# At most two result transfers under way: GpSimd waits for the landing of the last but one before it sends a tile

## The chip, the cores and the metric

The kernel runs on one core of a Trainium2 chip, in one launch. The metric is the time of one execution on the device, in microseconds, as the median of several runs; lower is better. The profile is one more execution, recorded by the hardware.

The engines of the core are TensorE (PE in the profile, with its weight loads as PEld), VectorE (DVE), ScalarE (ACT), GpSimd (POOL) and SyncE (SP). Each runs its own list of instructions in order and they meet at semaphores. SyncE, ScalarE and GpSimd can issue DMA transfers, which run on 16 DMA engines. In the profile q1 is the queue of the transfers that SyncE issues (hardware_dynamic) and q0 that of GpSimd's (software_dynamic).

## The reference

The input is x, 4 x 1024 rows of 256 numbers, with a context of 4 x 77 rows. Two blocks are added to x:

1. An alignment block: distances between context rows and normalised x rows, the cheapest monotone path through each distance table by dynamic programming, a walk back along it, and each context row added to the x rows that the path pairs it with.
2. A mixture of experts. For each of the 4096 rows (tokens) a gate picks 2 of 16 experts:

```
h   = silu(xf @ We1[e] + be1[e]) * (xf @ We3[e] + be3[e])
yo  = h @ We2[e] + be2[e]
y   = sum over the token's two experts of weight * yo
z   = silu(xf @ ws1 + bs1) * (xf @ ws3 + bs3) @ ws2 + bs2
x   = x + y + z
```

`We1` and `We3` are 256 x 128 for each expert, `We2` is 128 x 256. All is float32.

## The kernel before

The alignment block and the gate take the first 240 us or so. The gate gives each token two rows in a table `slot_rows` in memory, one in the segment of each of its experts; GpSimd scatters the normalised tokens there, 64 indirect transfers at line 706. The table is then read as tiles of 128 rows, each of one expert. There are at most `SLOT_TILES` = 79 such tiles for any routing; the tiles beyond those that a routing needs are spare and hold filling rows, whose target index lies beyond the end of `results`.

The expert loop runs a software pipeline over the 79 tiles, on all engines, eight tiles to a pass. For tile q:

- SyncE loads its rows into `xs` (eight buffers).
- TensorE turns them (L1277), ScalarE copies the turned tile (`xsT`, L945) and half of the expert's weights (`w_now`, L942), DVE copies the other half (L1882).
- TensorE makes both hidden halves, eight matmuls (L1287), and raises `h_done`. ScalarE takes the silu (L952), DVE the product (`hgT`, L1894).
- TensorE multiplies by the second weights (L1297), DVE adds the bias into a buffer `ys` (L1874; eight buffers, `ys_near` and `ys_far`) and raises `y_read`. DVE also writes the column of target rows `idx` (L1888; eight columns).
- GpSimd sends the tile (`send`, L722): an indirect DMA scatters the 128 rows of `ys` to their places in `results`. Each of the eight buffers has its own semaphore, `res_out[u]`, raised by 16 when the scatter has landed.

A send waits for `y_read` of its tile and for `h_done` of the third tile after it. It does not wait for any earlier send. Those who wait for a landing are DVE, which writes `idx` and `ys` of tile q only when send q - 8 has landed; SyncE, which waits for the landings of all tiles that hold real rows before it loads `results` back (L581, L584); ScalarE, which waits for the last landings of `res_out[4]` to `res_out[7]` ahead of the silu of group 7, whose output lies where `ys_far` was; and SyncE at the very end.

The tail: SyncE loads `results` in eight parts of 1024 KB (`back`), ScalarE scales them by the gate's weights (`scale_rows`, L963), DVE adds them to x (`combine`, L1908, L1912), while TensorE makes the last two groups of the shared expert z; SyncE writes x out (L594, L597).

Of the kernel before, what the change touches and what calls it, by code (L numbers as in the profile page):

```python
# [34 lines left out]
SLOT_TILES = (2 * TOK + E * (P - 1)) // P  # L35
# [20 lines left out]
def build(nc, x, ctx, gate_w, gate_b, we1, be1, we2, be2, we3, be3, ws1, bs1, ws2, bs2, ws3, bs3, out):  # L56
# [6 lines left out]
    def sem(name):  # L63
        return nc.alloc_semaphore(name)
# [206 lines left out]
    def ys(u):  # L271
        return (ys_near, ys_far)[u % 8 // 4][:, u % 4, :]
# [20 lines left out]
    def head(i, c):  # L293
        return isinstance(i, int) and 8 * i + c < 0
# [138 lines left out]
    res_out = [sem(f"res_out{i}") for i in range(8)]  # L433
# [48 lines left out]
    with nc.Block() as block:  # L482
# [120 lines left out]
        def _(pool):  # L603
# [113 lines left out]
            def send(i, u):  # L717
                pool.wait_ge(y_read, 8 * i + u + 1)
                if not isinstance(i, int) or 8 * i + u + 4 <= SLOT_TILES:
                    pool.wait_ge(h_done, 8 * i + u + 4)  # L720
                pool.sem_inc(passed, 1)
                pool.indirect_dma_start(  # L722
                    out=results, out_offset=bass.IndirectOffsetOnAxis(ap=idx[:, u:u + 1], axis=0),
                    in_=ys(u), in_offset=None, bounds_check=DUMP - 1,
                    oob_is_err=False).then_inc(res_out[u], 16)

            with pool.Fori(0, SLOT_TILES // 8) as i:
                for u in range(8):
                    send(i, u)
            for u in range(SLOT_TILES % 8):  # L730
                send(SLOT_TILES // 8, u)
# [582 lines left out]
        def _(dve):  # L1314
# [152 lines left out]
            for t in range(NT):  # L1467
                for part, (lo, _) in enumerate(PARTS):
                    if t == lo:
                        dve.wait_ge(cst_ready, part + 1)  # L1470
                if t + 2 == split_row:
                    dve.wait_ge(ctx_picked, PICK)
                start(dve.tensor_tensor(M[:, t, 1:W], R[:, t, 0:CW], R[:, t, 1:W], ALU.min))

                dve.tensor_tensor(F[:, t, 1:W], R[:, t, 0:CW], R[:, t, 1:W], ALU.is_le)
                settle()
                start(dve.tensor_tensor_scan(R[:, t + 1, :], M[:, t, :], cst[:, t, :], BIG,
                                             ALU.min, ALU.add))
                if t:
                    left_wins(t - 1)  # L1480
                settle()
                if t + 1 < NT:
                    dve.stream_shuffle(M[:, t + 1, 0:1], R[:, t + 1, CW:W], onward)
                if t == 0:
                    link(dve.memset(R[:, 1, 0:1], BIG))
# [485 lines left out]
```

## Time and profile before

| | |
|---|---|
| time, median of 3 runs | 391.34 us (389.91 to 395.83) |
| span of the profiled execution, first to last instruction | 421.1 us |
| the profiled execution's own time | not given beside the span |
| mean granted clock of TensorE in it | 0.882 of full speed |
| TensorE busy | 346.8 us, 82% |
| DVE busy | 294.6 us, 70% |
| ScalarE busy | 212.7 us, 51% |
| GpSimd busy | 160.9 us, 38% |
| sends (L722) | 40 of `ys_near`, 39.4 us; 39 of `ys_far`, 38.4 us |
| queue q0 | 6864 packets, 16.86 MB, 11.4% of 16 engines |
| queue q1 | 41679 packets, 46.30 MB, 36.6% of 16 engines |

Busy time of an engine is what it spent on its own work; waits, branches and the issuing of DMAs by SyncE and ScalarE are not in it. A send counts as GpSimd's work for as long as GpSimd prepares the transfer; the transfer itself comes after. "Issue" as the end of a wait means that the profile shows nothing that the engine waited for.

### The profile page before, as it was taken

How to read it: one execution, taken by the hardware profiler on the slowest of the kernel's cores; microseconds unless marked ns; L12 is line 12 of the kernel's file. 1: busy time of each engine (PE TensorE's matmuls, PEld its weight loads, DVE VectorE, ACT ScalarE, POOL GpSimd, SP SyncE). 2: the span in 40 equal slices, each digit the busy share in tenths (PEclk: the TensorE clock that was granted, in tenths of full speed). 3: DMA queues.
4: the chain of work that ended last, by engine and by line, in shares of the span. 5: the costliest groups of instructions: out<-in, count | busy, mean ns of one | idle time of the engine just before them, and what ended most of it. 6: DMA issues, size and time to landing. Idle time of an engine off the chain costs nothing.

```text
span 421.1 us, 10587 instructions
## 1 busy us (share of the span) xinstructions
PE 346.8 (82%) x2767; PEld 262.8 (62%) x2768; DVE 294.6 (70%) x1318; ACT 212.7 (51%) x586; POOL 160.9 (38%) x195
## 2 busy tenths in 40 slices
PE   5890499992079696996999889989999999999995
PEld 4680498991045343544455478877888888787564
DVE  3869898999917876586884335575657566656986
ACT  3576356753007867566511145454645455543790
POOL 8300010000000275575676724555555555456100
PEclk9996555555579998899999969999999999999999
DMA  8800689881220022222256844445444444434997
GB/s 257 246 11 25 181 250 299 196 210 49 63 53 5 26 90 77 76 102 75 98 192 205 271 127 130 149 143 153 139 152 133 137 125 130 130 126 174 412 385 253
DMA packets 48804, 63.74 MB, mean 151 GB/s; under 512 B 10550, under 2 KB 40572, under 8 KB 47743
## 3 DMA queue, kind: packets, MB, share of 16 engines
q1 hardware_dynamic: 41679, 46.30, 36.6%
q0 software_dynamic: 6864, 16.86, 11.4%
q8 instruction: 18, 0.29, 0.3%
q10 hardware_dynamic: 224, 0.12, 0.1%
q14 instruction: 19, 0.16, 0.1%
HBM read 34.94 MB, written 30.28 MB: 155 GB/s over the span
## 4 chain that ended last, share of the span: by engine, by line
PE 38%; DVE 22%; ACT 11%; POOL 9%; issue 8%; DMA 6%; another core or an unknown queue 4%; ACTq 1%; DVEq 0%; SPq 0%; POOLq 0%
POOL slot_rows L706 9%; PE psT L1297 7%; PE psT L1287 7%; PE psC L1287 6%; PE psD L1277 6%; ACT back L963 3%; DVE V L1552 2%; DMA back<-results 2%; DMA xk<-in_x 2%; PE psD L1074 2%; DVE mask L1546 1%; DVE A L1558 1%; DVE A L1559 1%; PE psT L1067 1%
## 5 line engine op out<-in xcount | busy, mean ns | idle before, releaser
L706 POOL DMA_INDIRECT slot_rows<-stage,slot x64 | 62.8, 982 | 42.0 <-issue 15.3
L1176 PE MATMUL psT<-x2T,sw 128*128 128x512 f32 x128 | 58.8, 603 | 0.0
L1297 PE MATMUL psT<-w,hgT 128*128 x158 | 50.0, 398 | 6.6 <-issue 3.1
L722 POOL DMA_INDIRECT results<-ys_near,idx x40 | 39.4, 986 | 40.0 <-PE psC L1287 23.5
L722 POOL DMA_INDIRECT results<-ys_far,idx x39 | 38.4, 985 | 30.0 <-PE psC L1287 12.8
L945 ACT ACTIVATE xsT<-psD 128x256 f32<-128x256 f32 x79 | 30.0, 380 | 28.6 <-PE psD L1277 24.0
L1287 PE MATMUL psT<-xsT,w_now 128*128 128x128 f32 x320 | 44.2, 283 | 0.0
L1287 PE MATMUL psC<-xsT,w_now 128*128 128x128 f32 x312 | 41.3, 275 | 0.0
L1287 PEld LDWEIGHTS psT<-xsT,w_now 128*128 128x128 f32 x320 | 40.6, 199 | 0.2
L1176 PEld LDWEIGHTS psT<-x2T,sw 128*128 128x128 f32 x128 | 23.4, 191 | 23.8 <-issue 23.4
L1287 PEld LDWEIGHTS psC<-xsT,w_now 128*128 128x128 f32 x312 | 38.0, 192 | 0.1
L942 ACT ACTIVATE w_now<-w 128x256 f32 x79 | 33.1, 419 | 6.0 <-issue 5.5
L1277 PE MATMUL psD<-ident,xs 128*128 128x128 f32 x158 | 31.9, 285 | 5.0 <-DMA xs<-slot_rows 3.0
L1882 DVE COPY w_now<-w 128x256 f32 x79 | 25.3, 323 | 10.5 <-issue 9.0
L1277 PEld LDWEIGHTS psD<-ident,xs 128*128 128x128 f32 x158 | 21.8, 146 | 16.4 <-ACT xsT L945 4.9
L1297 PEld LDWEIGHTS psT<-w,hgT 128*128 128x128 f32 x158 | 23.8, 190 | 12.0 <-issue 11.7
L1894 DVE SCALAR_TENSOR_TENSOR hgT<-psT,w,sg 128x128 f32<-128x128 f32 x40 | 14.0, 349 | 20.6 <-ACT sg L952 16.9
L1074 PEld LDWEIGHTS psD<-gwT,xT 128*128 128x128 f32 x128 | 28.1, 333 | 0.0
L678 POOL IOTA tile_no<- 128x79 f32 x1 | 0.2, 216 | 72.3 <-PE psT L1117 72.3
L952 ACT ACTIVATE sg<-psT,w 128x128 f32<-128x128 f32 x40 | 14.8, 371 | 25.6 <-PE psT L1287 12.4
L1074 PE MATMUL psD<-gwT,xT 128*128 128x16 f32 x128 | 27.4, 366 | 0.0
L884 ACT ACTIVATE silu<-psT,sb 128x512 f32<-128x512 f32 x16 | 10.9, 685 | 28.1 <-remote 12.7
(319 smaller groups left out, 754.8 us busy)
## 6 DMA issues: line engine op xcount, KB each, us to landing
xs<-slot_rows SPq DMA_DIRECT2D x79, 129.0 KB
back<-results SPq DMA_DIRECT2D x8, 1024.0 KB, 13.1
slot_rows<-fill SPq DMA_DIRECT2D x32, 129.0 KB, 4.5
xk<-in_x SPq DMA_DIRECT2D x4, 1024.0 KB, 10.6
out<-xk SPq DMA_DIRECT2D x7, 512.0 KB, 9.2
w<-in_L_ffn_We SPq DMA_DIRECT2D x1, 2048.0 KB, 12.7
b<-in_L_ffn_be SPq DMA_DIRECT2D x1, 2048.0 KB
slot_rows<-stage,slot POOLq DMA_INDIRECT x64
```

The lines of the kernel that those rows point to most:

```text
L706: pool.indirect_dma_start(out=slot_rows, out_offset=bass.IndirectOffsetOnAxis(ap=slot[:, w, T:T + 1], axis=0), in_=stage[:, T, :], in_offs ...
L722: pool.indirect_dma_start(out=results, out_offset=bass.IndirectOffsetOnAxis(ap=idx[:, u:u + 1], axis=0), in_=ys(u), in_offset=None, bounds ...
L942: act.activation(w_now[:, (c + 2) % 4, 1, :], w13f[:, bass.ds(E * WD + e, 2 * I)], ACT.Copy).then_inc(w_act, 1)
L945: act.activation(xsT[:, (c + 2) % 4, :, :].rearrange("p c t -> p (c t)"), psX[c % 2], ACT.Copy).then_inc(xT_copied, 1)
L952: act.activation(sg[:, c % 2, :], psH[c % 4][:, 0:P], ACT.Silu, bias=w13f[:, bass.ds(e + D, 1)]).then_inc(silu_done, 1)
L1074: mm = pe.matmul(psL[:, 4 * n + k, :], xT[:, n % 2, c, k, :], gwT[:, c, :], start=(c == 0), stop=(c == KC - 1))
L1176: mm = pe.matmul(psT[m][w][:, :, :].rearrange("p a b -> p (a b)"), (sw1, sw3)[w][:, c, m * P:(m + 1) * P], x2T[:, g, c, :], start=(c == 0) ...
L1277: mm = pe.transpose(psX[r % 2][:, k * P:(k + 1) * P], xs[:, r % 8, k * P:(k + 1) * P], ident[:, :])
L1287: mm = pe.matmul(psH[c % 4][:, lo:lo + P], w_now[:, c % 4, k, lo:lo + I], xsT[:, c % 4, k, :], start=(k == 0), stop=(k == KC - 1))
L1297: pe.matmul(psY[c % 2], hgT[:, (c - 2) % 4, :], w2f[:, bass.ds(e, D)], start=True, stop=True).then_inc(y_done, 1)
L1882: dve.tensor_copy(w_now[:, (c + 2) % 4, 0, :], w13f[:, bass.ds(e, 2 * I)]).then_inc(w_dve, 1)
L1894: dve.scalar_tensor_tensor(out=hgT[:, c % 4, :], in0=psH[c % 4][:, P:2 * P], scalar=w13f[:, bass.ds(e + D + 1, 1)], in1=sg[:, c % 2, :], o ...
```

## The change

In `send`, GpSimd gets a third wait: before send q it waits until send q - 2 has landed, on that send's own `res_out`. The first two sends of all have no such predecessor. For the test of that to be made when the program is built, the first eight sends are taken out of the loop and written out ahead of it; the loop then runs from pass 1 and the seven sends after the loop stay as they were.

```diff
                 pool.wait_ge(y_read, 8 * i + u + 1)
                 if not isinstance(i, int) or 8 * i + u + 4 <= SLOT_TILES:
                     pool.wait_ge(h_done, 8 * i + u + 4)
+                if not head(i, u - 2):
+                    pool.wait_ge(res_out[(u - 2) % 8], 16 * (i + (u - 2) // 8 + 1))
                 pool.sem_inc(passed, 1)
                 pool.indirect_dma_start(
                     out=results, out_offset=bass.IndirectOffsetOnAxis(ap=idx[:, u:u + 1], axis=0),
                     in_=ys(u), in_offset=None, bounds_check=DUMP - 1,
                     oob_is_err=False).then_inc(res_out[u], 16)
 
-            with pool.Fori(0, SLOT_TILES // 8) as i:
+            for u in range(8):
+                send(0, u)
+            with pool.Fori(1, SLOT_TILES // 8) as i:
                 for u in range(8):
                     send(i, u)
             for u in range(SLOT_TILES % 8):
```

`head(i, c)` is true where i is a plain number and 8 i + c is negative, that is for tiles before the first.

## Rows read from the trace of the kernel before

**Rows 1.** Stretches: us, busy of PE, PEld, DVE, ACT, POOL, clock, DMA share, GB/s.

```profile
253.50:387.30 133.80, 125.21 (x897) 109.45 (x896) 83.94 (x301) 69.64 (x221) 73.94 (x76) 1.00 0.44 135
384.50:421.00 36.50, 31.16 (x116) 19.32 (x114) 28.09 (x46) 18.84 (x46) 5.88 (x6) 1.00 0.91 345
```

**Rows 2.** Line 722: ns min/median/max, first and last start; idle before (us, times).

```profile
L722 POOL DMA_INDIRECT results<-ys_near,idx x40: 979/980/1087, 253.6 to 387.3; - x40
L722 POOL DMA_INDIRECT results<-ys_far,idx x39: 979/980/1050, 260.3 to 391.2; - x39
...
  PE psC L1287: 36.3, 18
  issue: 18.1, 45
```

**Rows 3.** Chain of waits around the last real send: start, us, what.

```profile
381.59 0.03 POOLq L722
...
382.33 2.10 DMA results<-ys_near,idx
...
384.45 0.33 SPq L584
...
384.83 7.11 DMA back<-results
```

**Rows 4.** The same chain from 375 to 421 us, shares by line.

```profile
by line: ACT back L963 25.6%; DMA back<-results 15.4%; issue 10.9%; DVE xk L1912 6.5%; ACT silu L884 5.2%; DMA results<-ys_near,idx 4.6%; DVE xk L1908 3.9%; PE psC L1287 3.2%; POOL results L722 3.1%; DVE xk L1924 2.8%; PE psT L1297 2.2%; PE
```

**Rows 5.** GpSimd in order of time: start, us, instruction, idle before and releaser.

```profile
316.37 0.98 POOL L722 DMA_INDIRECT results<-ys_near,idx  x1 [0.45 <-issue]
318.33 0.98 POOL L722 DMA_INDIRECT results<-ys_far,idx  x1 [0.98 <-PE psT L1287]
319.62 0.98 POOL L722 DMA_INDIRECT results<-ys_far,idx  x1 [0.31 <-PE psT L1287]
320.90 0.98 POOL L722 DMA_INDIRECT results<-ys_far,idx  x1 [0.30 <-issue]
323.71 0.98 POOL L722 DMA_INDIRECT results<-ys_far,idx  x1 [1.82 <-PE psC L1287]
325.25 0.98 POOL L722 DMA_INDIRECT results<-ys_near,idx  x1 [0.57 <-issue]
326.54 0.98 POOL L722 DMA_INDIRECT results<-ys_near,idx  x1 [0.30 <-issue]
```

**Rows 6.** Chain of waits at the last scatter of tokens.

```profile
238.49 2.83 DMA slot_rows<-stage,slot
```

**Rows 7.** DVE in order of time: the last `idx`.

```profile
385.76 0.21 DVE L1888 SCALAR_TENSOR_TENSOR idx<-xs,rowf 128x1 int32<-128x1 f32 x1
```

**Rows 8.** GpSimd in order of time: sends 70, 73 and 78.

```profile
379.25 0.98 POOL L722 DMA_INDIRECT results<-ys_far,idx  x1 [1.48 <-PE psC L1287]
...
384.62 0.98 POOL L722 DMA_INDIRECT results<-ys_near,idx  x1 [1.32 <-PE psT L1287]
...
391.15 0.98 POOL L722 DMA_INDIRECT results<-ys_far,idx  x1 [0.30 <-issue]
```

**Rows 9.** DMA queues, 381.3 to 382.25 us: packets, MB, share of 16 engines.

```profile
q8 instruction: 1, 0.02, 6.4%
```

**Rows 10.** DMA packets from 382.3 to 382.4 us, by size.

```profile
DMA packets 9, 0.03 MB, mean 328 GB/s; under 512 B 1, under 2 KB 1, under 8 KB 9
```

**Rows 11.** DMA queues, 396.7 to 396.8 us.

```profile
q0 software_dynamic: 1, 0.00, 0.6%
```

**Rows 12.** DMA queues, 396.8 to 400 us: the one row there.

```profile
q1 hardware_dynamic: 182, 1.36, 100.5%
```

**Rows 13.** ScalarE in order of time: silu of group 7.

```profile
402.72 0.69 ACT L884 ACTIVATE silu<-psT,sb 128x512 f32<-128x512 f32 x1
```

**Rows 14.** Groups of instructions: busy us, mean ns, idle before.

```profile
L1882 DVE COPY w_now<-w 128x256 f32 x79 | 25.3, 323 | 10.5 <-issue 9.0 <-PE psC L1287 1.3
```

**Rows 15.** DMA queues, 388.8 to 396.8 us.

```profile
q0 software_dynamic: 288, 0.00, 2.5%
```

## The prediction, made before the change was timed

> **What bounds the kernel now.** I read the table of stretches first. The expert loop, from the first send at 253.5 us to 387.3 us, takes 133.8 us of the 421.1 us span, and TensorE is busy for 125.21 of them, 94%, at a granted clock of 1.00, the upper level, 2.4 GHz [rows 1]. GpSimd is busy 73.94 us there. So TensorE sets the pace of the loop. GpSimd's one job in the loop is a send per tile, and its view of line 722 says what it waits for: TensorE's h_done, 18 times on psC for 36.3 us, while the 45 gaps put down to "issue" come to 18.1 us, 0.4 us each [rows 2]. 79 sends start between 253.6 and 391.2 us [rows 2]: 137.6 / 78 = 1.76 us a tile.
>
> The tail is different. The chain of waits goes through sends 71 and 72, numbered from 0, to the landing of 72, and only then SyncE issues the first load of `back` [rows 3]. Send 72 is thus the last with real rows, and 73 to 78 are the six spare tiles, whose rows all lie beyond the bound. From 384.5 us the DMA engines are 91% busy [rows 1], and ScalarE carries the rest: `back` at L963 is 25.6% of the chain from 375 us on [rows 4].
>
> **The change, part by part.**
>
> *The price of a satisfied wait.* Back to back, two sends start 1.28 us apart: 0.98 us of work and 0.30 between [rows 5]. The sequencer prepares the next send while the present one runs, and its instructions are short: the MOVE of send 72 takes 0.03 us on the chain [rows 3]. 77 more waits at an estimated 0.08 us (two or three such instructions each) are 6 us on an engine that idles 133.8 - 73.9 = 60 us in the loop [rows 1]. I cost it at nothing; without that cover it would cost the 6 us.
>
> *The first eight sends taken out of the loop.* One pass and one jump back less. The start of a pass costs 0.57 us of gap against 0.30 [rows 5], so one jump is worth 0.27 us, under GpSimd's idle time. Nothing either way.
>
> *The wait itself.* No view lists when a send lands, but the chain does for one: 72 starts at 382.33 and lands 2.10 us later [rows 3]. The other end is a scatter of the same queue into `slot_rows`, 2.83 us [rows 6]. I take 2.10 for the steady loop, as it is the same instruction. A wait must also end some time before the send can start: from the MOVE behind it to the start the chain shows 381.59 to 382.33, 0.74 us [rows 3], and with the end of the wait itself I estimate 0.8. So a send can't start sooner than 2.10 + 0.8 = 2.9 us behind the last but one. In the stretch from 316.37 to 326.54 us the distances of a send from the last but one are 3.25, 2.57, 4.09, 4.35 and 2.83 us [rows 5]. Two of five are too short, by 0.33 and 0.07 us; at that rate some 30 of 79 sends move, none by more than about 0.4 us. The next gap on TensorE, 1.82 us before the send at 323.71 [rows 5], takes the delay in.
>
> Who could feel a late send? Behind it on GpSimd stand only later sends. DVE waits for the send eight tiles back before it writes `idx` and `ys`. The tightest case is the last: `idx` of tile 78 is written at 385.76 us [rows 7] and send 70 started at 379.25 [rows 8]; even with a landing 3.1 us later that leaves 3.4 us. So the steady loop pays nothing.
>
> *Send 72.* It waits for 70, which started at 379.25 [rows 8]. Of 70 the last small packet, its semaphore's, is still to come at 382.3 [rows 10], after an instruction fetch had held a DMA engine since 381.3 [rows 9]. So 70 lands at about 382.35, and 72 can start at 382.35 + 0.8 = 383.15 instead of 382.33: **+0.82 us**, handed on one to one to the loads of `back`. Had 70 landed in 2.10 us, this would be nothing; with 2.83 us, +0.55. I take 0.82, since the row is of this very send.
>
> *The six spare sends.* They run beside the loads. 78 starts at 391.15 us [rows 8], a packet of the software queue is still there at 396.7 to 396.8 [rows 11], and none from 396.8 to 400 [rows 12]: 5.6 us to land. With two under way, 75 starts 5.6 + 0.8 us behind the start of 73 at 384.62 [rows 8], at 391.0, and 77 at 397.4. 74 starts at 386.05 (0.8 behind the landing of 72, now 385.25), 76 at 392.45 and 78 at 398.85. It lands at 404.45 us; the DMA engines are full until 400 at the least [rows 12]. ScalarE waits for exactly these landings (res_out 4 to 7) before the silu of group 7, which starts at 402.72 us now [rows 13], 403.54 with the loads later. Before, that wait had 6 us to spare; now it would end last, by **+0.91 us**. At 2.10 us for each landing it would be nothing; at 6.1 us, 1.5 us more, 2.4 us. I take the value of the row. ScalarE leads the chain of the tail [rows 4], so I count it in full.
>
> Sum: 0 in the loop, 0.82 + 0.91 = 1.7 us in the tail, with ends of 0 and 0.82 + 2.4 = 3.2. The profiled span of 421.1 us is 29.8 above the median of 391.3 us, and the profile does not say which stretch is shorter in the timed runs. If all shrink alike, by 7%, the pace is 1.64 us a tile, and two tiles, 3.28 us, still exceed 2.9. I carry the difference over as it is: 391.3 + 1.7 = **393.0 us**.
>
> **A rule that speaks against the loop's part.** While GpSimd writes a send's descriptors, DVE copies weights at L1882, 323 ns a copy, one per tile [rows 14]. All 79 sends take 979 to 1087 ns, median 980 [rows 2]: a copy costs a send 0.11 us at the most. If each landing came later by a whole copy, 2.42 us, the two-send cycle would be 3.22 us, 1.61 a tile, still under 1.76. The Trainium skill, page "SBUF — State Buffer", section "A bandwidth-pool intuition that's wrong (but worth ruling out)", says that a VectorE copy locks GpSimd out of a shared port while descriptors are due, so that a software-generated DMA of about 620 ns takes about 3100 ns. By that page the landing would be an estimated 2.5 us later, 2.7 us a tile and some 74 us more in all. The trace's narrow spread of send times speaks against it.
>
> **The rivals.**
>
> *No cost at all (0.30).* Send 70 or its counterpart lands in 2.1 us, because the instruction fetch falls elsewhere with the new code of GpSimd, and the spare sends land before ScalarE asks. For it: rows 9 show one fetch on one engine. Against: the loads fill the engines whatever GpSimd does. Time: 391.3 us.
>
> *The wait paces the loop, slower (0.10).* GpSimd sends two tiles per landing plus 0.8 us, so it becomes the bound once a landing takes more than 2 x 1.76 - 0.8 = 2.72 us on average. For it: the `slot_rows` scatter's 2.83 us [rows 6], and that the loads of `xs` share the engines. Against: 2.10 us for send 72, which however ran with no load beside it. At 2.83 us a send comes every 1.815 us, 0.055 late per tile, 4.0 us by send 72, all of it on the tail: with the spare sends' 0.9, 391.3 + 4.9 = 396.2 us. At send 70's 3.1 us the pace is 1.95 and the price 0.19 x 72 = 13.7 us: 405 us. The lock of DVE on GpSimd is a harsher form of it (0.02), by the rows no more than 0.3 us a landing and then 393.0 us again; the larger figure stands on the page alone.
>
> *A gain (0.06).* The spare sends get out of the way of the first loads. Their packets hold 2.5% of the engines from 388.8 to 396.8 us [rows 15]; of the 7.1 us for which the chain stands on the first load [rows 3] that is 0.2 us. 391.1 us.
>
> *The wait is passed without effect (0.02)*, were its count one landing too low; the formula gives 16 for send 2 and 16 i for the first of pass i, as the words say. 391.3 us.
>
> **How the numbers follow.** The forecast has 0.50. The range holds forecast, no cost, the gain and the milder half of the pacing: from the free case less the 1.4 us by which the fastest run before lies under the median, 389.9, rounded down to 389.5, to 396.2 us, and 1.3 us for the scatter of the runs, 397.5. A measurement of this kernel tells about 2% from no change: its three runs span 389.91 to 395.83 us. Over 399.2 us lie the harsher half of the pacing, 0.05, and 0.02 for its form with DVE, 0.07; under 383.5 us nothing that I can name, 0.02 kept; within, 0.91.
>
> **What would show it.** In the loop: GpSimd's sends never closer than about 2.9 us to the last but one, the pace still 1.76 us a tile, and TensorE still 94% busy. At the end: the real last send about 0.8 us later against TensorE's last matmul, spare sends in pairs some 6.4 us apart, and the silu of group 7 on ScalarE ended by a landing of `results`. I am wrong if DVE is seen waiting for `results` in the loop, if the pace of the loop leaves 1.76 us, or if landings in the loop are found well above 2.7 us.

## The result, and the profile after

The changed kernel takes 416.07 us, median of 4 runs (412.2 to 417.77), against 390.62 us before (4 runs, 389.64 to 395.83). The ratio is 1.058, with a 95% interval of 1.052 to 1.064: slower by 20 to 25 us. The forecast was 393.0 us, with a range to 397.5.

The profile of the changed kernel spans 416.0 us, as its timed runs do. The 421.1 us of the first profile of the kernel before does not fit its timed runs of 390 us; a second profile of that kernel (the first experiment, called the control below) spans 387.6 us, and from here on the changed kernel is compared with that one.

The page's part on the chain that ended last, of the changed kernel:

```profile
PE 35%; DMA 25%; DVE 21%; ACT 8%; issue 7%; POOL 2%; ACTq 1%; POOLq 0%; SPq 0%; DVEq 0%
DMA results<-ys_far,idx 11%; DMA results<-ys_near,idx 10%; PE psT L1180 8%; PE psT L1301 4%; PE psT L1291 4%; PE psC L1291 3%; DVE V L1556 2%; PE psC L1202 2%; PE psD L1281 2%; POOL slot_rows L706 2%; DMA xk<-in_x 2%; PE psD L1151 2%; PE psD L1078 2%; DVE mask L1550 1%; DVE A L1562 1%
```

The landings of `results` are 21% of the chain. The view of the sends (L724 now; the lines are two to four further down than before) names who waited for whom, in us and times:

```profile
L724 POOL DMA_INDIRECT results<-ys_near,idx x40: 979/980/1040, 243.6 to 381.1; - x40
L724 POOL DMA_INDIRECT results<-ys_far,idx x39: 977/979/1746, 250.2 to 390.1; - x39
...
  DVE idx L1892: 23.9, 42
  POOL results L724: 14.5, 8
```

The prediction named one sight that would refute it: DVE waiting for `results` in the loop. Here it is, 42 times of 79. DVE's own view of the writing of `idx` (L1892) says the same from its side; in the first trace that line waited for no landing:

```profile
  DMA results<-ys_near,idx: 12.1, 22
  DMA results<-ys_far,idx: 11.8, 20
```

GpSimd in order of time shows the new rhythm, to be held against [rows 5]:

```profile
312.82 0.98 POOL L724 DMA_INDIRECT results<-ys_far,idx  x1 [0.88 <-PE psT L1291]
314.28 0.98 POOL L724 DMA_INDIRECT results<-ys_far,idx  x1 [0.48 <-issue]
316.64 0.98 POOL L724 DMA_INDIRECT results<-ys_near,idx  x1 [1.38 <-DMA results<-ys_far,idx]
317.96 0.98 POOL L724 DMA_INDIRECT results<-ys_near,idx  x1 [0.34 <-issue]
319.91 0.98 POOL L724 DMA_INDIRECT results<-ys_near,idx  x1 [0.97 <-PE psT L1291]
```

Distances to the last but one are 3.82, 3.68 and 3.27 us, where before a send could follow at 2.57. The "PE" behind some of these gaps is not to be trusted: a wait for several semaphores has one name. The chain of waits splits one such distance:

```profile
314.28 2.85 DMA results<-ys_far,idx
...
317.16 0.09 POOL results L724
...
317.96 1.95 DMA results<-ys_near,idx
```

The send of 314.28 lands at 317.13, 2.85 us later, and the next but one starts at 317.96, 0.83 us after the landing. 2.85 + 0.83 = 3.68 us for two sends, 1.84 a tile. Over the whole loop it is (372.78 - 243.56) / 72 = 1.795 us a tile, from the first send to send 72, the last with real rows.

The semaphore events of this trace show the same for nearly every send: of sends 2 to 72, 60 start 0.83 to 0.94 us after the landing of the last but one, and 10 more start 1.28 us after the send just before them, which is GpSimd's own back-to-back distance.

### The profile page after: what moved, and what is told of

It reads as the page before. It is cut to its first block, busy times and chain, and to the rows that moved or that the text cites. A ratio compares the mean times of both kernels' runs of the same rounds, so it can differ in the third digit from the quotient of the medians.

```text
span 416.0 us, 10600 instructions
## 1 busy us (share of the span) xinstructions
PE 344.4 (83%) x2767; PEld 264.4 (64%) x2768; DVE 298.0 (72%) x1318; ACT 216.7 (52%) x586; POOL 161.4 (39%) x195
## 4 chain that ended last, share of the span: by engine, by line
PE 35%; DMA 25%; DVE 21%; ACT 8%; issue 7%; POOL 2%; ACTq 1%; POOLq 0%; SPq 0%; DVEq 0%
DMA results<-ys_far,idx 11%; DMA results<-ys_near,idx 10%; PE psT L1180 8%; PE psT L1301 4%; PE psT L1291 4%; PE psC L1291 3%; DVE V L1556 2%; PE psC L1202 2%; PE psD L1281 2%; POOL slot_rows L706 2%; DMA xk<-in_x 2%; PE psD L1151 2%; PE psD L1078 2%; DVE mask L1550 1%; DVE A L1562 1%
## 5 line engine op out<-in xcount | busy, mean ns | idle before, releaser
L724 POOL DMA_INDIRECT results<-ys_near,idx x40 | 39.3, 983 | 44.7 <-PE psC L1291 16.4
L724 POOL DMA_INDIRECT results<-ys_far,idx x39 | 39.8, 1020 | 34.6 <-issue 16.3
L1291 PE MATMUL psT<-xsT,w_now 128*128 128x128 f32 x320 | 43.8, 281 | 0.0
L1291 PE MATMUL psC<-xsT,w_now 128*128 128x128 f32 x312 | 42.3, 279 | 0.0
L1180 PEld LDWEIGHTS psT<-x2T,sw 128*128 128x128 f32 x128 | 23.1, 190 | 27.5 <-issue 22.0
L1291 PEld LDWEIGHTS psC<-xsT,w_now 128*128 128x128 f32 x312 | 38.9, 195 | 0.3
L1892 DVE SCALAR_TENSOR_TENSOR idx<-xs,rowf 128x1 int32<-128x1 f32 x79 | 17.0, 216 | 24.8 <-DMA results<-ys_near,idx 12.1
L1281 PE MATMUL psD<-ident,xs 128*128 128x128 f32 x158 | 30.9, 278 | 2.3 <-DMA xs<-slot_rows 2.2
```

Of the source, the lines that this page charges most:

```text
L724: pool.indirect_dma_start(out=results, out_offset=bass.IndirectOffsetOnAxis(ap=idx[:, u:u + 1], axis=0), in_=ys(u), in_offset=None, bounds ...
L1180: mm = pe.matmul(psT[m][w][:, :, :].rearrange("p a b -> p (a b)"), (sw1, sw3)[w][:, c, m * P:(m + 1) * P], x2T[:, g, c, :], start=(c == 0) ...
L1281: mm = pe.transpose(psX[r % 2][:, k * P:(k + 1) * P], xs[:, r % 8, k * P:(k + 1) * P], ident[:, :])
L1291: mm = pe.matmul(psH[c % 4][:, lo:lo + P], w_now[:, c % 4, k, lo:lo + I], xsT[:, c % 4, k, :], start=(k == 0), stop=(k == KC - 1))
L1892: dve.scalar_tensor_tensor(out=idx[:, c % 8:c % 8 + 1], in0=xs[:, c % 8, D + 1:ROW], scalar=rowf[:, bass.ds(q, 1)], in1=xs[:, c % 8, D:D + 1],
```

## The experiments

The theory after the result, the **rate theory**: with two transfers under way GpSimd sends two tiles per landing plus restart, about 3.6 us, and that paces the loop, as DVE soon stands behind it for lack of a free buffer; a smaller part lies in the tail, where ScalarE waits for the spare sends. Its rivals: the loss sits in the tail alone; or in the instructions and the layout of GpSimd's code; or in a fixed cost per send. The edits shown below are to the changed kernel, unless a run is said to be of the kernel before.

**The kernel before, once more, with a profile.**

> The kernel before, unchanged, for a profile of an execution near its timed 390.6 us. Rate theory (the wait lets GpSimd send two tiles per landing plus about 1.2 us, so it paces the loop): without the wait the loop must run clearly faster than the changed kernel's 1.79 us a tile, at 1.5 to 1.6, so that 72 tiles give 15 to 20 us of the 25 us lost. Tail theory (the loss sits with the six spare sends and ScalarE's wait for them): the loop runs at about 1.76 us a tile here too, as in the first profile of the kernel before, and the 25 us lie behind send 72.

Measured: 389.62 us, span 387.6 us. Here are the view of its sends and a stretch from the first send to send 72 (columns as in [rows 1]), followed by the same stretch of the changed kernel:

```profile
L722 POOL DMA_INDIRECT results<-ys_near,idx x40: 977/978/1032, 237.4 to 353.0; - x40
L722 POOL DMA_INDIRECT results<-ys_far,idx x39: 978/978/1152, 243.6 to 356.9; - x39
...
  issue: 35.4, 70
...
DMA to landing us min/median/max: 2.1/2.4/6.4
```

```profile
237.42:348.68 111.26, 111.26 (x866) 104.01 (x866) 79.75 (x289) 70.91 (x217) 70.61 (x73) 1.00 0.51 156
```

```profile
243.56:372.78 129.22, 122.70 (x894) 110.86 (x893) 86.34 (x300) 74.22 (x220) 70.80 (x73) 0.99 0.45 134
```

The loop of the kernel before runs at 111.26 / 72 = 1.545 us a tile, and TensorE is busy for all of it; the first trace, at (382.33 - 253.59) / 72 = 1.79, was not how this kernel usually runs. With the change the same stretch takes 129.22 us, 18.0 us more. Behind the start of send 72 the control has 387.6 - 348.7 = 38.9 us left and the changed kernel 416.0 - 372.8 = 43.2 us: 4.3 us more. The last 6.1 us of the 28.4 between the two spans lie ahead of the first send (237.42 against 243.56 us); the last experiment returns to them.

The landing, where this view holds it, is 2.4 us in the median, not 2.10. The view holds 20 landings, all of two of the eight buffers. Taken for all 73 sends with real rows, each up to the last recorded event of its semaphore, landings are 2.5 us in the median, 2.6 in the mean and at most 4.5; in the changed kernel they are 2.5, 2.7 and at most 4.3. So the cap hardly changes the landing; it makes GpSimd wait for it.

What was different in the first trace? One sign is in the register instructions ahead of DVE's L1874 (ns, min/median/max; the first trace, then this one):

```profile
L1874 DVEq FUSED_REGOPS  x79: 7/46/705, 251.9 to 387.6; - x79
```

```profile
L1874 DVEq FUSED_REGOPS  x79: 46/46/53, 235.7 to 354.3; - x79
```

Single such instructions took up to 0.7 us there. Why they did in that one execution stays open.

**The written-out sends alone.**

```diff
-                if not head(i, u - 2):
-                    pool.wait_ge(res_out[(u - 2) % 8], 16 * (i + (u - 2) // 8 + 1))
```

> The first eight sends written out ahead of the loop, without the new wait. Rate theory and tail theory: 390.6 us within 1%. Code theory (the other layout of GpSimd's code and its fetches cost the time): most of the 25 us, so over 405 us.

Measured: 391.48 us, ratio to the kernel before 0.999, interval 0.996 to 1.002. The code theory falls.

**The same instructions with a wait that is always met.**

```diff
-                if not head(i, u - 2):
-                    pool.wait_ge(res_out[(u - 2) % 8], 16 * (i + (u - 2) // 8 + 1))
+                if not head(i, u - 8):
+                    pool.wait_ge(res_out[u], 16 * i)
```

> The changed kernel with the wait turned to send q - 8, which DVE has already waited for: the same instructions, a wait that is always met. Rate theory and tail theory: 390.6 us within 1%. Instruction theory (a further register wait on GpSimd in each send costs some tenths of a us in series): 79 times 0.1 to 0.3 us, 398 to 414 us.

Measured: 391.39 us, ratio 0.999, interval 0.995 to 1.003. A third register wait in 71 of the 79 sends costs nothing that can be measured; the instruction theory falls with it.

**Three under way.**

```diff
-                if not head(i, u - 2):
-                    pool.wait_ge(res_out[(u - 2) % 8], 16 * (i + (u - 2) // 8 + 1))
+                if not head(i, u - 3):
+                    pool.wait_ge(res_out[(u - 3) % 8], 16 * (i + (u - 3) // 8 + 1))
```

> The wait turned to send q - 3, so three transfers may be under way. Rate theory: the cycle of 2.35 + 1.18 us now carries three sends, 1.18 us a tile, under the 1.28 us at which GpSimd sends back to back, so the loop pays nothing; the spare sends land in two trips of 5 to 6 us instead of three, so 0 to 3 us in the tail: 390 to 394 us. Tail theory: half of the 25 us stay, about 403 us.

Measured: 391.25 us, ratio 1.000, interval 0.996 to 1.003, and a loop of (348.47 - 237.19) / 72 = 1.546 us a tile. Its sends:

```profile
  issue: 33.9, 65
...
DMA to landing us min/median/max: 2.1/2.4/6.9
```

The landings are as long as before, the gaps of GpSimd nearly so (six sends still wait for a landing, 5.3 us in all), and three sends fit into one landing and restart: with a mean landing of 2.6 us that is (2.6 + 0.83) / 3 = 1.1 us a tile, less than the loop's 1.545. One transfer more takes the whole cost away, the tail's too.

**The wait in the loop alone, and for the spare sends alone.**

Only the condition in front of the new wait changes. For the loop alone:

```diff
-                if not head(i, u - 2):
+                if not head(i, u - 2) and (not isinstance(i, int) or 8 * i + u <= 72):
                     pool.wait_ge(res_out[(u - 2) % 8], 16 * (i + (u - 2) // 8 + 1))
```

For the spare sends alone:

```diff
-                if not head(i, u - 2):
+                if isinstance(i, int) and 8 * i + u > 72:
                     pool.wait_ge(res_out[(u - 2) % 8], 16 * (i + (u - 2) // 8 + 1))
```

> The new wait kept for sends 2 to 72 and left out for the six spare sends. Rate theory: the loop at 1.79 us a tile instead of 1.545, 72 x 0.25 = 18 us, and no wait of ScalarE for landings: 407 to 411 us. Tail theory: under 395 us.

> The new wait only for sends 73 to 78. Rate theory: the loop at 1.545 us a tile; what is left is ScalarE's wait for send 78 before the silu of group 7, 4.5 us in the changed kernel's trace: 393 to 397 us. Tail theory: 408 us or more.

Measured: the loop alone 407.94 us, ratio 1.046 (1.043 to 1.050); the spare sends alone 394.69 us, ratio 1.013 (1.008 to 1.019). 4.6% and 1.3% of 390.5 us are 18.0 and 5.1 us, 23.1 together; the changed kernel's 5.8% are 22.6. The two parts add up. In the first of them DVE waits as in the changed kernel, and the loop runs at (367.61 - 239.27) / 72 = 1.78 us a tile:

```profile
  DVE idx L1892: 21.3, 37
  POOL results L724: 15.1, 10
```

In the second the loop is free, (349.11 - 237.50) / 72 = 1.550 us a tile, and the chain of the tail shows ScalarE standing for 4.5 us until the silu of group 7:

```profile
365.84 3.58 DMA results<-ys_far,idx
369.42 4.48 issue
...
373.98 0.28 ACT silu L888
```

The "issue" there is the wait for `res_out`: by its semaphore's events the last spare send lands 0.15 us before that silu starts. The changed kernel has it at the same place:

```profile
390.07 1.75 DMA results<-ys_far,idx
391.82 1.20 ACT back L967 x3
393.02 4.47 issue
...
397.58 0.28 ACT silu L888
```

Its spare sends of the second and third pair go out as follows, columns as in [rows 5]:

```profile
381.14 1.04 POOL L724 DMA_INDIRECT results<-ys_near,idx  x1 [4.18 <-DMA results<-ys_near,idx]
...
388.02 1.75 POOL L724 DMA_INDIRECT results<-ys_far,idx  x1 [4.13 <-issue]
390.07 1.36 POOL L724 DMA_INDIRECT results<-ys_far,idx  x1 [0.30 <-issue]
```

The last of them starts at 390.07 us, 17.3 us after send 72; in the control it is 356.85 - 348.68 = 8.2 us.

**A slower TensorE, without and with the change.** Both kernels turn each tile four times, writing the same values again.

```diff
-                    for k in range(KC):
+                    for k in 4 * list(range(KC)):
                         mm = pe.transpose(psX[r % 2][:, k * P:(k + 1) * P], xs[:, r % 8, k * P:(k + 1) * P], ident[:, :])
```

> The kernel before, with the turning of each tile on TensorE made four times instead of once (the same values written again), to slow TensorE's pace without touching sends. Three more pairs at 0.43 us or less: 1.545 + 0.66 to 1.29 us a tile, 2.2 to 2.8 us; 440 to 490 us. By itself it parts no theories; it is the pair of the next run.

> The changed kernel with the same slower TensorE. Rate theory: with TensorE above 1.8 us a tile the two-send cycle of 3.5 us, 1.75 a tile, is no longer the bound, so the loop is as long as in the run before; only the tail's 4 us stay, so 0 to 6 us over it. Instruction or contention theories (each capped send costs TensorE's chain a fixed time): the full 18 us and more stay over it.

Measured: 443.71 us without (ratio to the kernel before 1.138, 1.134 to 1.142), 447.24 us with (1.146, 1.139 to 1.152): 3.5 us between them, though the two intervals touch. The loops take (400.24 - 241.83) / 72 = 2.200 and (401.22 - 242.78) / 72 = 2.201 us a tile: in the loop the change now costs nothing. GpSimd's idle time before the sends, without and then with the change:

```profile
  PE psC L1287: 53.4, 36
  PE psT L1287: 45.4, 36
```

```profile
  PE psC L1291: 54.3, 36
  PE psT L1291: 42.5, 34
```

Nearly every send waits for TensorE in both. With the same 79 sends and the same waits, a fixed cost per send on TensorE's chain would have stayed; the loop's 18 us are gone, while behind send 72 the changed kernel's trace is still longer, 45.7 us against 39.7. This parts the rate theory from such a fixed cost (one on GpSimd itself is what the always-met wait above speaks against), and it shows the kernel as the prediction saw it: at a slow pace the cap is free.

**One under way.**

```diff
-                if not head(i, u - 2):
-                    pool.wait_ge(res_out[(u - 2) % 8], 16 * (i + (u - 2) // 8 + 1))
+                if not head(i, u - 1):
+                    pool.wait_ge(res_out[(u - 1) % 8], 16 * (i + (u - 1) // 8 + 1))
```

> The wait turned to send q - 1: one transfer under way. Rate theory: one send per landing plus 1.18 us, 2.30 + 1.18 = 3.48 us a tile, so the loop's 72 tiles take 251 us instead of 111, 139 us more; the six spare sends one after the other, some 7 us each instead of 1.3, add about 25 us at ScalarE: 540 to 570 us. Any theory without the landing in the cycle: far less, under 450 us.

Measured: 543.14 us in one run, 3 us over the low end of what was expected. The loop takes (485.12 - 240.42) / 72 = 3.40 us a tile against 3.48 expected. Sends, landing, and who waited:

```profile
  DVE idx L1892: 138.5, 68
...
  ACT silu L888: 17.3, 1
...
DMA to landing us min/median/max: 2.1/2.4/8.4
```

DVE waits for a landing before 68 of 79 tiles, 138.5 us, and the loop is 72 x (3.40 - 1.545) = 133 us longer. The 73 sends with real rows land in 2.5 us in the mean; with the restart that is 3.3 us, close to the 3.40 a tile.

**The changed kernel once more.**

> The changed kernel once more, for a second profile. Its first send came 6 us later than that of the kernel before. If that is the scatter of the front part from run to run, the first send lies between 237 and 244 us here, anywhere; if it belongs to the change, at 243 to 244 us again. The loop at 1.79 us a tile and the tail behind send 72 at 41 us either way.

Measured: 415.94 us. The first send starts at 240.6 us, so its late start in the first profile was mostly scatter of the front part: it starts at 237.2 to 241.8 us in the versions without a cap of one or two in the loop and at 239.3 to 243.6 us in those with one. Whether the cap has a small part in that is not shown. The loop takes (370.29 - 240.61) / 72 = 1.801 us a tile, and behind the start of send 72 lie 414.1 - 370.3 = 43.8 us, not the 41 expected. The view of the sends now names ScalarE's wait; the landings that it holds are ten, all of one buffer, and the 73 real sends of this trace have 2.6 us in the median:

```profile
  ACT silu L888: 4.9, 1
...
DMA to landing us min/median/max: 2.4/2.9/8.1
```

No version beats the kernel before; three under way equals it.

## Why the prediction was wrong, point by point

**The pace of the loop, 1.76 us a tile: wrong, the first step that failed.** It was read from the one trace at hand, whose span stood 29.8 us above the timed median. The prediction noted that gap, tried a loop shorter by 7%, 1.64 us, and went on with the trace. The runs show 1.545 us: of the 33.5 us between the two spans of that kernel, 128.74 - 111.26 = 17.5 lay in this loop and 16.2 before it, where the first send came at 253.6 us instead of 237.4.

**The landing, 2.10 us: mis-sized, the second.** It was the one landing that the chain showed, of send 72, and the text said itself that this one ran with no load beside it. It is the least of the distribution: 2.1 at the minimum, 2.5 in the median and 2.7 in the mean of the changed kernel's 73 real sends. The restart, estimated at 0.8 us, was right: 0.83. The mean gives a cycle of (2.66 + 0.83) / 2 = 1.75 us a tile, most of the way to the measured 1.795; the 10 sends that stand behind the one before them may be the rest, which is not shown. The view's median of 2.4 would give 1.62 and a loss of only 5 us: the long landings count.

The two had to fail together. With a landing of 2.10 the cycle is (2.10 + 0.83) / 2 = 1.47 us a tile, under even the true pace; with the true cycle of 1.795 and the pace of 1.76 the price is 0.035 x 72 = 2.5 us. The prediction's own turning point, a landing of twice the pace less 0.8 us, falls from 2.72 to 2.29 us with the true pace, and the median landing of 2.5 lies over it.

**"The steady loop pays nothing": wrong as a consequence.** DVE's slack is real, but a slack is a stock, and the cap takes from it at every tile. In the changed kernel `idx` of tile 8 is written 4.4 us after the landing of send 0; at tile 19 (268.4 us) DVE waits for the first time, and from tile 24 on before most tiles. From the first send to 267 us TensorE is busy without a break, 23.44 of 23.44 us, so the loss starts only when the stock is gone. The rival "the wait paces the loop" had the mechanism, the place and the formula, at a chance of 0.10. Its landing of 2.83 us even gave a cycle of 1.815 us, close to the measured 1.795; its price of 5 to 14 us was too low because it was counted from the pace of 1.76. From the true pace it is 72 x 0.25 = 18 us, what the loop alone costs.

**Signs that fit by luck.** The changed loop's 1.795 us a tile lies near the predicted 1.76, and TensorE is busy for 122.70 of 129.22 us, 95%, near the predicted 94%. Both were named as signs of a loop paced by TensorE, and here GpSimd's wait paced it: these two numbers could not part the theories, DVE's waits could.

**The tail, 1.7 us: mechanism right, size off.** ScalarE does wait for the spare sends before the silu of group 7. The term of 0.91 us measured 4.5 to 4.9 us as ScalarE's wait, and the spare sends alone cost 5.1 us (2.9 to 7.3 by the interval). They go in three pairs; the first sends of the second and third pair, at 381.14 and 388.02 us, follow 6.9 us apart instead of the 6.4 forecast, and in the last pair the partner comes 2.05 us behind (390.07). It starts 17.3 us behind send 72 where 15.7 were forecast (398.85 - 383.15), and lands 7.4 us later where 5.6 were taken. The 5.6 us were short already in their own trace: by its semaphore's events send 78 landed there after 6.05 us, 0.4 us behind the last packet that was read. The 0.82 us for send 72 by itself can't be told from the loop's rate and was not measured; its premise, a landing of 3.1 us for send 70, did not recur (2.4 us in the changed kernel).

**The wait's instructions and the written-out sends at nothing: right,** each with an interval inside 0.5% of the kernel before.

**The lock between DVE and GpSimd:** in the changed kernel the sends with real rows took 977 to 1075 ns, and landings of 2.5 us in the median bear no 2.5 us of delay. One spare send took 1746 ns; no run shows why. The Trainium skill, page "SBUF — State Buffer", section "A bandwidth-pool intuition that's wrong (but worth ruling out)", gives about 3100 ns for a GpSimd transfer beside a VectorE copy, and has the transfer blocked until that copy has ended. The copies of this loop take 0.32 us each [rows 14], and its trace does not show the larger figure; whether they cost a landing some tenths of a us is not shown.

## What to carry to other kernels

A cap of N transfers under way sets a rate, N per landing plus restart, and is free only while that is faster than the pace of the loop behind it; buffers further back delay the moment at which this is felt, they do not pay for it. Size the landing by the mean of many, long ones included, under the loop's own load, not by one quiet transfer. Before taking a pace from a trace, hold its span against the timed runs: where they differ by 30 us, the bound of a stage may be another one in the runs that count.

## What the runs showed of the hardware

A scatter of 128 KB in rows of 1 KB landed 2.1 us after its start on GpSimd at the least, 2.5 us in the median and 4.5 us at the most (the control's 73 sends with real rows). Spare tiles, whose rows all lie out of bounds, still took 6.2 to 6.7 us to land in the control when SyncE's loads filled the DMA engines (sends 74 to 78). In the changed kernel a send that waited for a landing started 0.83 to 0.94 us after it. And one execution in which short register instructions took up to 0.7 us ran its loop at 1.79 us a tile instead of 1.545, at the same granted clock of 1.00 [rows 1]; whether the one made the other is not shown.
